# Moving the column sums of gamma*W2 from VectorE to TensorE, and beta's share from the layer's output to the residual, in an eight-core graph layer in float32

## The chip, the cores and the metric

The kernel runs on the 8 cores of one Trainium2 chip. Each core takes 16 of the 128 graphs, and nothing is exchanged between cores. The metric is the device time of the slowest core, in microseconds (us). TensorE is written PE, VectorE DVE, ScalarE ACT, GpSimd POOL and SyncE, which issues all transfers here, SP.

## What is computed

For each of 128 graphs with 128 nodes and 512 features, two hypergraph convolutions with a layer norm between them, then a residual and a final norm. The reference, cut to what matters:

```python
def hypergraph_conv(x, adj, W, b):
    H = (adj != 0).astype(x.dtype)
    w = adj.reshape(N, -1)[:, :C]                       # adj's first row
    xw = jnp.einsum('ncd,hd->nch', x, W)
    Dn = 1 / einsum('nce,ne->nc', H, w)                 # 0 where not > 0
    Be = 1 / H.sum(axis=1)                              # 0 where not > 0
    m = Be[:, :, None] * jnp.einsum('nce,nch->neh', H, xw)
    return Dn[:, :, None] * jnp.einsum('nce,neh->nch', H, m) + b

h = relu(hypergraph_conv(x, adj, W1, b1))               # 512 -> 1024
h = layer_norm(h, gamma, beta)
y = hypergraph_conv(h, adj, W2, b2)                     # 1024 -> 512
out = layernorm(x + (y + x))                            # eps 1e-5, no gain
```

The graph part is one 128x128 operator per graph, called G. With mu and rstd of the first norm, row by row, W2 already multiplied by gamma (W2g), the kernel uses

```
y = G ((h W2g - mu colsum(W2g)) rstd + beta W2) + b2
```

so it needs two vectors of 512: `cbb`, the column sums of gamma*W2, and `wbb`, the sum of beta*W2, each held in all 128 partitions.

## The kernel before

**Tiles and batches.** A core works in four batches (b = 0 to 3) of four graphs (g = 0 to 3, GB = 4), whose 4 x 128 columns stand side by side (COLS = 512). HT = 8 is the number of 128-row tiles of the hidden layer, DT = 4 that of the input. Every large product is made in three parts for accuracy: each factor is split into a high part in fp32r (ACT copies it) and the rest (DVE subtracts), and PE adds high*high, high*low and low*high in one bank. So `w2h`/`w2l`, `rh`/`rl`, `ath`/`atl`, `yh`/`yl` and `gth`/`gtl` are such pairs.

**Order of a batch.** PE: `hidden(b, ht)` for the 8 tiles (L335, L336, L340); within it the operator of the next batch (`operator(b + 1)`, L305). Then `project(b, i, ...)` for the four graphs (24 matmuls each: L463, L464, L465), with `transpose_operator(b + 1)` (L313) inside the first one, the norm's statistics (L403) inside the second, `aggregate_x(b + 1, i)` (L327) after each, and `aggregate_y` (L420, L421, L423) for one graph at a time in the one bank `p_agg`. ACT makes `relu` twice and the square per tile; DVE makes `rl`, the running sums, and the square's. After the last tile DVE makes the first norm's mean and variance (`first_norm`, L785 to L798), then for each graph of the batch `centre` (L809: product plus `cbb` times the negative mean), `normalised` (L819: times rstd plus `wbb`, into `ys`), ACT's copy `yh` (L630), DVE's `split_y` (L841), and after PE's `aggregate_y` the sum `add_residual` (L850, `t_sb`), whose end lets PE use `p_agg` for the next graph. POOL raises variances to -0.5.

**First batch.** SP loads adjacency, x, W1 in four parts, W2 in two halves (`load_w2`), the first half into `x_ring[1]`. ACT and DVE split W1 and W2 as they land, and between that DVE adds up both sums one tile of W2 at a time: `add_gamma(ht)` (L710, L714) into `centred[:, 0]`, four right after W1's last split and four after the last tile, and `add_beta(ht)` (L720, L724) into `wbb`. These are sums over the tiles only; `column_sums` (L383, L385) and `weight_beta` (L391, L393) then sum over the partitions by a product with a matrix of ones, each in a high and a low part (ACT L617, L619; DVE `split_sum`, L730), and ACT copies the banks out (`cbb` L621, `wbb` L623).

**Last batch.** Its last graph is made in two halves of 256 columns (`halved`): `shift_last` (L826, L829) prepares the shift, `normalised_half` (L835) makes `ys` from the bank in one instruction, and PE aggregates it in one part (L415).

**What sets the order.** Each engine runs its own program in the written order; semaphores named after what is ready tie them together. Nothing is planned or reordered. In all that follows, *the handover* is `aggregate_y` of graph 2 of the first batch (the third of PE's L420), after which PE begins batch 1.

Of the kernel before, what the change touches and what calls it, by code (L numbers as in the profile page):

```python
# [12 lines left out]
P = 128  # L13
CORES = 8

GB = 4
# [9 lines left out]
def adj_resnorm_kernel(nc, x, adjt, w1t, vectors, w2t, b2, out):  # L26
# [24 lines left out]
    with ExitStack() as ctx:  # L51
# [6 lines left out]
        def sem(name):  # L58
# [11 lines left out]
        vectors_sb = sb("vectors_sb", [P, 3, HT])  # L70
        b1c, gammac, betac = (vectors_sb[:, i] for i in range(3))
# [4 lines left out]
        neghalf = sb("neghalf", [P, GB])  # L76
# [6 lines left out]
        beht_w = sb("beht_w", [P, GB, P + 1])  # L83
# [4 lines left out]
        small = sb("small", [P, 14, GB])  # L88
# [13 lines left out]
        block_sums = sb("block_sums", [P, 2, GB * BLOCKS])  # L102
        row_sums = sb("row_sums", [P, 2, GB])
        own_sums = sb("own_sums", [P, 2 * GB, BLOCKS])
        fold = sb("fold", [P, P])
        own_block = sb("own_block", [P, BLOCKS])

        centred = sb("centred", [P, 2, DI])
        ys = sb("ys", [P, 2, DI])
# [3 lines left out]
        t_sb = sb("t_sb", [P, GB, DI])  # L113
        STATS = 6
# [9 lines left out]
        s_and_d = [acc[:, :HALF * (P + 1)].rearrange("p (g c) -> p g c", g=HALF) for acc in (p_prep, p_stat)]  # L124
# [16 lines left out]
        gamma_sum, beta_sum = centred[:, 0], wbb[:]  # L141
        sum_high, sum_low = ([part[:, i] for i in range(2)] for part in (yh, yl))
# [11 lines left out]
        ones_ready, consts_ready, ident_zeroed, ident_ready = (  # L154
            sem(n) for n in ("ones_ready", "consts_ready", "ident_zeroed", "ident_ready"))
# [4 lines left out]
        gamma_steps, colsum_done, cbb_ready = sem("gamma_steps"), sem("colsum_done"), sem("cbb_ready")  # L160
# [19 lines left out]
        centred_ready, shift_steps, ys_ready, yl_ready, t_ready = (  # L180
            sem(n) for n in ("centred_ready", "shift_steps", "ys_ready", "yl_ready", "t_ready"))
# [8 lines left out]
        BE_STEPS, D_STEPS, VAR1_STEPS, SUM_STEPS = 3, 7, 6, HT - 1  # L190
# [28 lines left out]
        def _(sp):  # L219
# [68 lines left out]
        def _(pe):  # L288
# [5 lines left out]
            def operator(b):  # L294

                pe.wait_ge(w_ready, b + 1)
# [82 lines left out]
            def column_sums():  # L379

                pe.wait_ge(ones_r_ready, 1)
                pe.wait_ge(sum_high_ready, 1)
                pe.matmul(p_agg[:], ones_r[:], sum_high[0], start=True, stop=False)  # L383
                pe.wait_ge(sum_low_ready, 1)
                pe.matmul(p_agg[:], ones_r[:], sum_low[0], start=False, stop=True).then_inc(colsum_done, 1)  # L385

            def weight_beta():

                pe.wait_ge(var1_steps, 1)
                pe.wait_ge(sum_high_ready, 2)  # L390
                pe.matmul(p_prep[:], ones_r[:], sum_high[1], start=True, stop=False)  # L391
                pe.wait_ge(sum_low_ready, 2)
                pe.matmul(p_prep[:], ones_r[:], sum_low[1], start=False, stop=True).then_inc(w2beta_done, 1)  # L393
# [12 lines left out]
            def aggregate_y(b, piece):  # L406
# [5 lines left out]
                if piece.halved:  # L412

                    pe.wait_ge(ys_ready, piece.n + 1)
                    pe.matmul(acc, gt[:, piece.g], ys[:, of_y, piece.cols], start=True, stop=True).then_inc(agg_done, 1)  # L415
# [10 lines left out]
            def between_terms(b, i, ht, first, last_batch):  # L426
# [7 lines left out]
                if (i, ht) == (2, 1) and first:  # L434
                    column_sums()
# [12 lines left out]
            def project(b, i, piece, first, last_batch):  # L448
# [8 lines left out]
                for ht in range(HT):  # L457
# [44 lines left out]
        def _(act):  # L502
# [93 lines left out]
            def body(b, first, last_batch):  # L596
# [458 lines left out]
```

## Time and profile before

| | us |
|---|---|
| median of 3 runs | 239.41 |
| fastest of them | 239.29 |
| profiled execution, its own time | 238.95 |
| span of its slowest core (5), first to last instruction | 237.4 |
| spans of the 8 cores | 235.5 to 237.4 |

The profiled execution's own time is 1.55 us more than the span of its slowest core. A matmul's record overlaps the next one's, so the distance of two starts is what one costs, not its length. In the timelines the columns are the start, the length, engine, line, operation, names and shapes, and in brackets how long the engine had sat idle and what ended that; rows with xN merge N instructions.

### The profile page before, as it was taken

How to read it: one execution, taken by the hardware profiler on the slowest of the kernel's cores; microseconds unless marked ns; L12 is line 12 of the kernel's file. 1: busy time of each engine (PE TensorE's matmuls, PEld its weight loads, DVE VectorE, ACT ScalarE, POOL GpSimd, SP SyncE). 2: the span in 40 equal slices, each digit the busy share in tenths (PEclk: the TensorE clock that was granted, in tenths of full speed). 3: DMA queues.
4: the chain of work that ended last, by engine and by line, in shares of the span. 5: the costliest groups of instructions: out<-in, count | busy, mean ns of one | idle time of the engine just before them, and what ended most of it. 6: DMA issues, size and time to landing. Idle time of an engine off the chain costs nothing.

```text
span 237.3 us, 3828 instructions; the slowest of 8 cores (235.5 to 237.4 us)
## 1 busy us (share of the span) xinstructions
PE 221.2 (93%) x1065; PEld 182.6 (77%) x1065; DVE 181.5 (76%) x374; ACT 111.5 (47%) x189; POOL 25.2 (11%) x42
## 2 busy tenths in 40 slices
PE   7799899599898999999999999999999999999980
PEld 6686688488687888888888888888888888888770
DVE  3487999998989689984875489966876479657782
ACT  2476989511323688621222778620232886601121
POOL 1000000001102320001021130001022230001022
PEclk9999999889999999999999999999999999999996
DMA  5999210500000002700600004000000004000012
GB/s 106 291 270 303 55 44 0 180 0 1 0 3 0 0 1 99 302 0 0 177 4 0 0 3 178 0 1 3 0 0 0 4 0 178 0 3 0 0 71 107
DMA packets 6180, 14.15 MB, mean 60 GB/s; under 512 B 528, under 2 KB 528, under 8 KB 5776
## 3 DMA queue, kind: packets, MB, share of 16 engines
q1 hardware_dynamic: 6160, 13.91, 18.5%
q8 instruction: 9, 0.15, 0.2%
q14 instruction: 11, 0.09, 0.1%
HBM read 9.71 MB, written 4.19 MB: 59 GB/s over the span
## 4 chain that ended last, share of the span: by engine, by line
PE 61%; DVE 16%; issue 9%; DMA 6%; ACT 3%; SPq 2%; DVEq 1%; POOLq 0%; POOL 0%; ACTq 0%
PE p_main L336 9%; PE p_main L335 9%; PE p_main L340 9%; DMA x_sb<-w2t 6%; PE p_main L463 6%; PE p_main L465 6%; PE p_main L464 6%; PE p_at L327 3%; DVE w2l L704 2%; DVE ys L819 2%; PE p_stat L464 2%; PE p_stat L465 2%; PE p_stat L463 2%; DVE rl L896 1%; DVE sums L752 1%
## 5 line engine op out<-in xcount | busy, mean ns | idle before, releaser
L335 PE MATMUL p_main<-ath,w1h 128*128 128x512 f32 x128 | 51.1, 399 | 1.5 <-ACT rr L566 1.5
L336 PE MATMUL p_main<-ath,w1l 128*128 128x512 f32 x128 | 50.5, 395 | 0.0
L340 PE MATMUL p_main<-atl,w1h 128*128 128x512 f32 x128 | 49.9, 395 | 0.0
L463 PE MATMUL p_main<-w2h,rh 128*128 128x512 f32 x96 | 39.6, 413 | 0.0
L464 PE MATMUL p_main<-w2l,rh 128*128 128x512 f32 x96 | 38.5, 401 | 0.0
L465 PE MATMUL p_main<-w2h,rl 128*128 128x512 f32 x96 | 38.5, 401 | 0.0
L896 DVE TENSOR_TENSOR rl<-rr,rh 128x512 fp32r<-128x512 f32 x32 | 22.0, 687 | 11.4 <-ACT rr L566 11.0
L335 PEld LDWEIGHTS p_main<-ath,w1h 128*128 128x128 f32 x128 | 24.1, 188 | 7.4 <-issue 1.9
L630 ACT ACTIVATE yh<-ys 128x512 fp32r<-128x512 f32 x15 | 9.5, 632 | 40.7 <-DVE ys L819 40.7
L340 PEld LDWEIGHTS p_main<-atl,w1h 128*128 128x128 f32 x128 | 24.1, 188 | 5.7
L336 PEld LDWEIGHTS p_main<-ath,w1l 128*128 128x128 f32 x128 | 24.1, 188 | 5.4
L561 ACT ACTIVATE rh<-p_main,vectors_sb 128x512 fp32r<-128x512 f32 x32 | 21.8, 680 | 10.6 <-PE p_main L340 10.5
L542 ACT ACTIVATE ath<-p_at 128x512 fp32r<-128x512 f32 x16 | 9.5, 595 | 28.5 <-PE p_at L327 28.5
L465 PEld LDWEIGHTS p_main<-w2h,rl 128*128 128x128 f32 x96 | 18.5, 192 | 4.4
L566 ACT ACTIVATE rr<-p_main,vectors_sb 128x512 f32<-128x512 f32 x32 | 21.7, 679 | 0.0
L570 ACT ACTIVATE rq<-rr 128x512 f32<-128x512 f32 x32 | 20.3, 633 | 2.9
L463 PEld LDWEIGHTS p_main<-w2h,rh 128*128 128x128 f32 x96 | 18.5, 192 | 3.9 <-issue 0.2
L464 PEld LDWEIGHTS p_main<-w2l,rh 128*128 128x128 f32 x96 | 18.5, 192 | 3.8
L995 POOL TENSOR_TENSOR small<-small,neghalf 128x1 f32<-128x1 f32 x16 | 12.1, 755 | 84.3 <-DVE small L865 84.3
L574 ACT ACTIVATE t_sb<-t_sb,small 128x512 f32<-128x512 f32 x15 | 12.2, 810 | 15.6 <-POOL small L998 15.6
L327 PEld LDWEIGHTS p_at<-gt,x_sb 128*128 128x128 f32 x128 | 16.4, 191 | 2.7 <-issue 1.5
L327 PE MATMUL p_at<-gt,x_sb 128*128 128x128 f32 x128 | 16.8, 276 | 1.1 <-DVE atl L695 1.1
(125 smaller groups left out, 338.3 us busy)
## 6 DMA issues: line engine op xcount, KB each, us to landing
x_sb<-x SPq DMA_DIRECT2D x3, 1024.0 KB, 6.3
out<-t_sb SPq DMA_DIRECT2D x3, 1024.0 KB, 4.3
adjt_sb<-adjt SPq DMA_DIRECT2D x4, 256.0 KB, 4.5
x_sb<-x SPq DMA_DIRECT2D x2, 512.0 KB, 7.0
resid<-w1t SPq DMA_DIRECT2D x2, 512.0 KB, 10.8
x_sb<-w2t SPq DMA_DIRECT2D x1, 1024.0 KB, 14.8
t_sb<-w2t SPq DMA_DIRECT2D x1, 1024.0 KB, 9.6
out<-t_sb SPq DMA_DIRECT2D x4, 256.0 KB, 2.5
```

The lines of the kernel that those rows point to most:

```text
L327: last = pe.matmul(p_at[dt % 2][:, g * P:(g + 1) * P], x_ring[b % 2][:, dt, g], gt[:, g], start=True, stop=True)
L335: pe.matmul(p_main[ht % MAIN][:], w1h[:, dt, cols], ath[:, dt], start=dt == 0, stop=False)
L336: pe.matmul(p_main[ht % MAIN][:], w1l[:, dt, cols], ath[:, dt], start=False, stop=False)
L340: last = pe.matmul(p_main[ht % MAIN][:], w1h[:, dt, cols], atl[:, dt], start=False, stop=dt == DT - 1)
L463: pe.matmul(acc, rh[:, ht, rows], w2h[:, ht, piece.cols], start=ht == 0, stop=False)
L464: pe.matmul(acc, rh[:, ht, rows], w2l[:, ht, piece.cols], start=False, stop=False)
L465: last = pe.matmul(acc, rl[:, ht, rows], w2h[:, ht, piece.cols], start=False, stop=ht == HT - 1)
L561: act.activation(rh[:, ht], p_main[ht % MAIN][:], ACT.Relu, bias=bias).then_inc(rh_ready, 1)
L566: act.activation(rr[:, ht % RS], p_main[ht % MAIN][:], ACT.Relu, bias=bias).then_inc(r_ready, 1)
L570: act.activation(rq[:, ht % RS], rr[:, ht % RS], ACT.Square).then_inc(q_ready, 1)
L574: act.activation(t_sb[:, g], t_sb[:, g], ACT.Identity, bias=bias2[:, g:g + 1], scale=rstd2[:, g:g + 1]).then_inc(norm_ready, 1)
L896: dve.tensor_tensor(rl[:, ht], rr[:, ht % RS], rh[:, ht].bitcast(F32), ALU.subtract)\
```

## The change

`add_gamma` and the split of its sum are gone. Instead, behind every one of the 8 steps of the first graph's product (`project` with i = 0 in the first batch), PE multiplies the matrix of ones with `w2h[:, ht]` and with `w2l[:, ht]` into `p_agg`; the 16 products add up to the column sums of gamma*W2, and `column_sums` with its 2 matmuls is gone. `wbb` is no longer added to `y` but goes through the operator by hand: since G(1 wbb) is the row sum of G times `wbb`, `operator` gets one more column of ones (`beht_w` of 130 columns), `scale_operator` two small products that give the row sums `g_sums`, and `add_beta_term` adds `g_sums` times `wbb` to the residual of each graph. With that `normalised` is gone: ACT makes `yh` from `centred` with rstd as its scale, `split_y` becomes a scalar_tensor_tensor that multiplies too, and `ys` is left only as `ys_last` for the last graph. `scale_operator` now folds `above` into `drec` for all four graphs first. Last, the small tensors are allocated behind the large ones.

```diff
-        gamma_sum, beta_sum = centred[:, 0], wbb[:]
-        sum_high, sum_low = ([part[:, i] for i in range(2)] for part in (yh, yl))
+        beta_sum = wbb[:]
+        sum_high, sum_low = spare[:, 0], spare[:, 1]
...
-        BE_STEPS, D_STEPS, VAR1_STEPS, SUM_STEPS = 3, 7, 6, HT - 1
+        BE_STEPS, D_STEPS, VAR1_STEPS, SUM_STEPS = 3, 9, 6, HT - 1
...
-                    sp.wait_ge(gamma_steps, HT // 2)
...
+                if b == 0:
+                    pe.wait_ge(ones_column_ready, 1)
...
+            def add_column_sums(ht):
+
+                if ht == 0:
+                    pe.wait_ge(ones_r_ready, 1)
+                pe.matmul(p_agg[:], ones_r[:], w2h[:, ht], start=ht == 0, stop=False)
+                last = pe.matmul(p_agg[:], ones_r[:], w2l[:, ht], start=False, stop=ht == HT - 1)
+                if ht == HT - 1:
+                    last.then_inc(colsum_done, 1)
...
-                if (i, ht) == (2, 1) and first:
-                    column_sums()
...
+                    if i == 0 and first:
+                        add_column_sums(ht)
...
-                    act.wait_ge(gamma_steps, HT)
-                    act.activation(sum_high[0], gamma_sum, ACT.Copy).then_inc(sum_high_ready, 1)
-                    act.wait_ge(beta_steps, HT)
-                    act.activation(sum_high[1], beta_sum, ACT.Copy).then_inc(sum_high_ready, 1)
                     act.wait_ge(colsum_done, 1)
                     act.activation(cbb[:], p_agg[:], ACT.Copy).then_inc(cbb_ready, 1)
+                    act.wait_ge(beta_steps, HT)
+                    act.activation(sum_high, beta_sum, ACT.Copy).then_inc(sum_high_ready, 1)
                     act.wait_ge(w2beta_done, 1)
                     act.activation(wbb[:], p_prep[:], ACT.Copy).then_inc(wbb_ready, 1)
...
-                        act.wait_ge(ys_ready, piece.n + 1)
-                        act.activation(yh[:, piece.n % 2], ys[:, piece.n % 2], ACT.Copy).then_inc(yh_ready, 1)
+                        if i == 0:
+                            act.wait_ge(rstd1_ready, b + 1)
+                        if piece.n > 1:
+                            act.wait_ge(agg_done, piece.n - 1)
+                        act.wait_ge(centred_ready, piece.n + 1)
+                        act.activation(yh[:, piece.n % 2], centred[:, piece.n % 2], ACT.Copy,
+                                       scale=rstd1[:, piece.g:piece.g + 1]).then_inc(yh_ready, 1)
...
-                last_graphs = halves[1]
-                dve.wait_ge(d_steps, n + D_STEPS - 1)
-                dve.tensor_tensor(drec[:, last_graphs], drec[:, last_graphs], above[:, last_graphs], ALU.mult)\
-                   .then_inc(d_steps, 1)
+                dve.wait_ge(d_steps, n + 6)
+                dve.tensor_tensor(drec, drec, above, ALU.mult).then_inc(d_steps, 1)
...
+                dve.wait_ge(d_steps, n + 7)
+                for half, graphs in enumerate(halves):
+                    dve.tensor_tensor(g_sums[:, b % 2, graphs], s_and_d[half][:, :, P + 1], drec[:, graphs], ALU.mult)\
+                       .then_inc(d_steps, 1)
...
-            def normalised(b, piece):
-                if b == 0 and piece.g == 0:
+            def add_beta_term(b, g):
+
+                if b == 0 and g == 0:
                     dve.wait_ge(wbb_ready, 1)
...
+                dve.wait_ge(resid_ready, GB * b + g + 1)
+                dve.wait_ge(d_steps, D_STEPS * (b + 1))
+                dve.scalar_tensor_tensor(resid[:, g], wbb[:], g_sums[:, b % 2, g:g + 1], resid[:, g],
+                                         ALU.mult, ALU.add).then_inc(resid_full, 1)
...
-                dve.scalar_tensor_tensor(centred[:, 1], cbb[:], shift1[:, g:], wbb[:], ALU.mult, ALU.add)\
-                   .then_inc(shift_steps, 1)
+                dve.wait_ge(yh_ready, GB * NB - 2)
+                dve.wait_ge(yl_ready, GB * NB - 2)
+                dve.tensor_scalar(centred[:, 1], cbb[:], shift1[:, g:], None, ALU.mult).then_inc(shift_steps, 1)
...
-                    normalised(b, piece)
-
...
                     split_y(piece)
+                    add_beta_term(b, i)
...
                     normalised_half(half)
+                    add_beta_term(b, half.g)
                     graph_statistics(second)
```

**Place one: PE, in the first graph's product** (batch 0, i = 0, steps ht = 3 and 4; between them, L313, the transposes of the next batch's operator). Before:

```order
L463 MATMUL p_main<-w2h,rh 128x512
L464 MATMUL p_main<-w2l,rh 128x512
L465 MATMUL p_main<-w2h,rl 128x512
L313 MATMUL p_prep<-ident,g_sb 128x128 x2
L313 MATMUL p_stat<-ident,g_sb 128x128 x2
L463 MATMUL p_main<-w2h,rh 128x512
L464 MATMUL p_main<-w2l,rh 128x512
L465 MATMUL p_main<-w2h,rl 128x512
```

After (L467 to L469 are the product, L318 the transposes, L388 and L389 the new matmuls with ones):

```order
L467 MATMUL p_main<-w2h,rh 128x512
L468 MATMUL p_main<-w2l,rh 128x512
L469 MATMUL p_main<-w2h,rl 128x512
L388 MATMUL p_agg<-w2h,ones_r 128x512
L389 MATMUL p_agg<-w2l,ones_r 128x512
L318 MATMUL p_prep<-ident,g_sb 128x128 x2
L318 MATMUL p_stat<-ident,g_sb 128x128 x2
L467 MATMUL p_main<-w2h,rh 128x512
L468 MATMUL p_main<-w2l,rh 128x512
L469 MATMUL p_main<-w2h,rl 128x512
L388 MATMUL p_agg<-w2h,ones_r 128x512
L389 MATMUL p_agg<-w2l,ones_r 128x512
```

Two matmuls with ones stand behind each step, ahead of the transposes and behind them.

**Place two: DVE, from the end of the first norm to the second graph's low part, first batch.** Before:

```order
L730 TENSOR_TENSOR yl<-centred,yh 128x512
L724 SCALAR_TENSOR_TENSOR wbb<-t_sb,vectors_sb,wbb 128x512 x2
L743 SCALAR_TENSOR_TENSOR resid<-x_sb,b2b 128x512
L730 TENSOR_TENSOR yl<-wbb,yh 128x512
L743 SCALAR_TENSOR_TENSOR resid<-x_sb,b2b 128x512
L809 SCALAR_TENSOR_TENSOR centred<-cbb,small,p_main 128x512
L743 SCALAR_TENSOR_TENSOR resid<-x_sb,b2b 128x512
L819 SCALAR_TENSOR_TENSOR ys<-centred,small,wbb 128x512
L695 TENSOR_TENSOR atl<-p_at,ath 128x512
L841 TENSOR_TENSOR yl<-ys,yh 128x512
L809 SCALAR_TENSOR_TENSOR centred<-cbb,small,p_main 128x512
L819 SCALAR_TENSOR_TENSOR ys<-centred,small,wbb 128x512
```

After:

```order
L727 SCALAR_TENSOR_TENSOR wbb<-t_sb,vectors_sb,wbb 128x512 x2
L746 SCALAR_TENSOR_TENSOR resid<-x_sb,b2b 128x512
L733 TENSOR_TENSOR spare<-wbb,spare 128x512
L746 SCALAR_TENSOR_TENSOR resid<-x_sb,b2b 128x512
L814 SCALAR_TENSOR_TENSOR centred<-cbb,small,p_main 128x512
L746 SCALAR_TENSOR_TENSOR resid<-x_sb,b2b 128x512
L708 TENSOR_TENSOR atl<-p_at,ath 128x512
L847 SCALAR_TENSOR_TENSOR yl<-centred,small,yh 128x512
L824 SCALAR_TENSOR_TENSOR resid<-wbb,g_sums,resid 128x512
L814 SCALAR_TENSOR_TENSOR centred<-cbb,small,p_main 128x512
L708 TENSOR_TENSOR atl<-p_at,ath 128x512
L847 SCALAR_TENSOR_TENSOR yl<-centred,small,yh 128x512
```

The split of gamma's sum and `normalised` (`ys`) are gone, `split_y` is a scalar_tensor_tensor, and an instruction on `resid` stands behind each `split_y`.

**Place three: DVE, the last batch, from the last piece of statistics of graph 1 to the second half of graph 3.** Before:

```order
L856 BN_STATS bns<-t_sb 128x6
L835 SCALAR_TENSOR_TENSOR ys<-p_at,small,centred 128x256
L861 BN_AGGR mean_var<-bns 128x2
L865 TENSOR_SCALAR small<-mean_var 128x1
L850 TENSOR_TENSOR t_sb<-p_agg,resid 128x512
L850 TENSOR_TENSOR t_sb<-p_prep,resid 128x256
L856 BN_STATS bns<-t_sb 128x6 x2
L861 BN_AGGR mean_var<-bns 128x2
L835 SCALAR_TENSOR_TENSOR ys<-p_at,small,centred 128x256
```

After:

```order
L862 BN_STATS bns<-t_sb 128x6
L839 SCALAR_TENSOR_TENSOR ys_last<-p_at,small,centred 128x256
L824 SCALAR_TENSOR_TENSOR resid<-wbb,g_sums,resid 128x512
L867 BN_AGGR mean_var<-bns 128x2
L871 TENSOR_SCALAR small<-mean_var 128x1
L856 TENSOR_TENSOR t_sb<-p_agg,resid 128x512
L856 TENSOR_TENSOR t_sb<-p_prep,resid 128x256
L862 BN_STATS bns<-t_sb 128x6 x2
L867 BN_AGGR mean_var<-bns 128x2
L839 SCALAR_TENSOR_TENSOR ys_last<-p_at,small,centred 128x256
```

An instruction on `resid` stands behind the first `normalised_half` and ahead of everything that comes after it.

## Rows read from the trace of the kernel before

**Rows 1.** The page, part 1: busy time, share and count of each engine.
```profile
PE 221.2 (93%) x1065; PEld 182.6 (77%) x1065; DVE 181.5 (76%) x374; ACT 111.5 (47%) x189; POOL 25.2 (11%) x42
```

**Rows 2.** Windows of core 5 (engines' busy us, clock, DMA share), a middle batch.
```profile
80.00:130.00 50.00, 50.00 (x240) 41.34 (x239) 38.10 (x80) 24.04 (x42) 6.10 (x8) 1.00 0.23 69
```

**Rows 3.** Waits of TensorE, core 5: total us, times, longest us.
```profile
PE p_prep L313 <- DVE g_sb L677: 2.8, 2, 2.3
PE p_agg L420 <- DVE t_sb L850: 1.2, 2, 0.7
PE p_at L327 <- DVE atl L695: 1.1, 1, 1.1
```

**Rows 4.** Timeline of core 5, ScalarE, around the landing of W2.
```profile
20.85 1.96 ACT L556 ACTIVATE w2h<-x_sb,vectors_sb 128x512 fp32r<-128x512 f32 x3 [1.53 <-DMA x_sb<-w2t]
...
23.28 0.67 ACT L566 ACTIVATE rr<-p_main,vectors_sb 128x512 f32<-128x512 f32 x1
```

**Rows 5.** Timeline of core 5, VectorE, the same stretch.
```profile
21.55 2.46 DVE L714 SCALAR_TENSOR_TENSOR centred<-x_sb,vectors_sb,centred 128x512 f32<-128x512 f32 x3
24.05 0.69 DVE L896 TENSOR_TENSOR rl<-rr,rh 128x512 fp32r<-128x512 f32 x1
```

**Rows 6.** Timeline of core 5, VectorE, scale_operator(1).
```profile
43.11 0.17 DVE L668 RECIPROCAL small<-small 128x2 f32<-128x2 f32 x1
43.38 0.16 DVE L671 TENSOR_TENSOR small<-small 128x2 f32<-128x2 f32 x1
43.49 0.73 DVE L677 TENSOR_SCALAR g_sb<-p_prep,small 128x128 f32<-128x128 f32 x2
```

**Rows 7.** Timeline of core 5, TensorE, the first and second graph's product.
```profile
44.36 0.41 PE L313 MATMUL p_prep<-ident,g_sb 128*128 128x128 f32 x2 [2.32 <-DVE g_sb L677]
...
45.14 0.39 PE L464 MATMUL p_main<-w2l,rh 128*128 128x512 f32 x1
45.37 0.40 PE L465 MATMUL p_main<-w2h,rl 128*128 128x512 f32 x1
...
48.97 1.05 PE L327 MATMUL p_at<-gt,x_sb 128*128 128x128 f32 x8
...
54.76 0.30 PE L403 MATMUL p_prep<-block_sums,fold 128*128 128x32 f32 x2
```

**Rows 8.** Windows of core 4 (engines' busy us, clock), around the same gap.
```profile
42.00:44.00 2.00, 0.12 (x1) 0.15 (x2) 1.82 (x11) 0.79 (x3) 0.00 (x0) 1.00 0.89 294
44.00:48.00 4.00, 4.00 (x13) 3.22 (x13) 4.00 (x8) 2.17 (x5) 0.00 (x0) 0.57 0.25 98
```

**Rows 9.** Timeline of core 5, VectorE, before and after the first norm.
```profile
51.09 0.71 DVE L714 SCALAR_TENSOR_TENSOR centred<-t_sb,vectors_sb,centred 128x512 f32<-128x512 f32 x1
...
56.17 0.18 DVE L785 TENSOR_TENSOR own_sums<-p_prep,own_block 128x32 f32<-128x32 f32 x1
...
57.68 0.69 DVE L730 TENSOR_TENSOR yl<-centred,yh 128x512 fp32r<-128x512 f32 x1
```

**Rows 10.** Timeline of core 5, VectorE, the first batch's graphs.
```profile
63.20 0.74 DVE L819 SCALAR_TENSOR_TENSOR ys<-centred,small,wbb 128x512 f32<-128x512 f32 x1
63.86 0.68 DVE L695 TENSOR_TENSOR atl<-p_at,ath 128x512 fp32r<-128x512 f32 x1
64.77 0.69 DVE L841 TENSOR_TENSOR yl<-ys,yh 128x512 fp32r<-128x512 f32 x1 [0.23 <-ACT yh L630]
...
66.22 0.75 DVE L819 SCALAR_TENSOR_TENSOR ys<-centred,small,wbb 128x512 f32<-128x512 f32 x1
...
73.44 0.68 DVE L850 TENSOR_TENSOR t_sb<-p_agg,resid 128x512 f32<-128x512 f32 x1
```

**Rows 11.** Timeline of core 5, VectorE, the last batch.
```profile
216.12 0.69 DVE L841 TENSOR_TENSOR yl<-ys,yh 128x512 fp32r<-128x512 f32 x1 [0.83 <-ACT yh L630]
...
226.57 0.47 DVE L835 SCALAR_TENSOR_TENSOR ys<-p_at,small,centred 128x256 f32<-128x256 f32 x1
...
229.59 0.48 DVE L835 SCALAR_TENSOR_TENSOR ys<-p_at,small,centred 128x256 f32<-128x256 f32 x1
```

More of the change, by code:

```diff
@@ L113, in adj_resnorm_kernel @@
         t_sb = sb("t_sb", [P, GB, DI])
+        vectors_sb = sb("vectors_sb", [P, 3, HT])
+        b1c, gammac, betac = (vectors_sb[:, i] for i in range(3))
+        neghalf = sb("neghalf", [P, GB])
+        beht_w = sb("beht_w", [P, GB, P + 2])
+        small = sb("small", [P, 14, GB])
+        g_sums = sb("g_sums", [P, 2, GB])
+        block_sums = sb("block_sums", [P, 2, GB * BLOCKS])
+        row_sums = sb("row_sums", [P, 2, GB])
+        own_sums = sb("own_sums", [P, 2 * GB, BLOCKS])
+        own_block = sb("own_block", [P, BLOCKS])
         STATS = 6
@@ L377, in first_hidden @@
                         aggregate_x(0, dt + 2)
[L379 to L385, printed above, removed]
+            def add_column_sums(ht):
[5 more added lines that the diff above has]
+                    last.then_inc(colsum_done, 1)
             def weight_beta():
                 pe.wait_ge(var1_steps, 1)
[L390 to L393, printed above, removed]
+                pe.wait_ge(sum_high_ready, 1)
+                pe.matmul(p_prep[:], ones_r[:], sum_high, start=True, stop=False)
+                pe.wait_ge(sum_low_ready, 1)
+                pe.matmul(p_prep[:], ones_r[:], sum_low, start=False, stop=True).then_inc(w2beta_done, 1)
             def statistics(b, last_batch):
@@ L412, in aggregate_y @@
                 if piece.halved:
-                    pe.wait_ge(ys_ready, piece.n + 1)
-                    pe.matmul(acc, gt[:, piece.g], ys[:, of_y, piece.cols], start=True, stop=True).then_inc(agg_done, 1)
+                    pe.wait_ge(ys_ready, piece.n - (GB * NB - 1) + 1)
+                    pe.matmul(acc, gt[:, piece.g], ys_last[:, piece.cols], start=True, stop=True).then_inc(agg_done, 1)
                     return
@@ L661, in scale_operator @@
                 n = D_STEPS * b
+                if b > 1:
+                    dve.wait_ge(resid_full, GB * (b - 1))
                 for half, graphs in enumerate(halves):
@@ L840, in split_y @@
                 dve.wait_ge(yh_ready, piece.n + 1)
-                dve.tensor_tensor(yl[:, piece.n % 2], ys[:, piece.n % 2], yh[:, piece.n % 2].bitcast(F32),
-                                  ALU.subtract).then_inc(yl_ready, 1)
+                if piece.n > 1:
+                    dve.wait_ge(agg_done, piece.n - 1)
+                dve.scalar_tensor_tensor(yl[:, piece.n % 2], centred[:, piece.n % 2], rstd1[:, piece.g:piece.g + 1],
+                                         yh[:, piece.n % 2].bitcast(F32), ALU.mult, ALU.subtract).then_inc(yl_ready, 1)
             def add_residual(b, piece):
@@ L881, in _ @@
             dve.wait_ge(consts_loaded, 16)
-            for ht in range(HT // 2):
-                add_gamma(ht)
             split_w2_after = {0: (0, 1), 1: (2, 3), 3: (4,), 4: (5,), 6: (6, 7)}
@@ L923, in body @@
                 if first:
-                    for ht in range(HT // 2, HT):
-                        add_gamma(ht)
                     add_beta(4)
```

60 lines of the change are left out of this document (18 added, 42 removed).

## The prediction, made before the changed kernel ran

> **What bounds the kernel now.** I read the page first, then windows, TensorE's waits, and the timelines around those waits. The page gives PE 221 us of a span of 237.4 [rows 1], and in a middle batch PE is busy 50.00 of 50 us, DVE 38 [rows 2]. What DVE saves there is worth nothing, and the change gives PE nothing to do there but one more column in four small matmuls. So only the stretches with waits of PE count, and those are few [rows 3]: 2.8 us for the operator's transposes (2.3 of it at one place of the first batch), 1.1 for `atl`, 1.2 in two waits for `t_sb`, the longest 0.7. That longest one is the handover, and the other 0.5 stands in the last batch. The time is therefore the sum of three: up to the handover, then PE without a break, then the end.
>
> The first part begins with the landing of W2: ACT sat idle 1.53 us for it [rows 4], and ends with DVE's `t_sb` of graph 1, started at 73.44 [rows 10], for which PE waits 0.7. From `rl` at 24.05 on [rows 5] DVE runs with hardly a pause, and it is DVE that sets the handover. This is the stretch from which the change takes 8 additions and a subtraction. The question is whether they were what DVE was late with.
>
> **The first four additions of gamma.** They run from W2's landing to 21.55 + 2.46 = 24.01. But the next instruction, `rl` at 24.05, needs ACT's `rr`, which ends at 23.28 + 0.67 = 23.95 [rows 4, 5], behind three splits of W2 that stay. These four filled a wait exactly. Gain: 0 to 0.05, taken as 0.
>
> **`scale_operator`.** Two dependent small instructions stand 0.27 apart (43.11 to 43.38), and `g_sb` now starts 0.11 after the last of them [rows 6]. After the change it needs that product, then two more small ones behind it: 0.27 + 0.08 + 0.1 = 0.45 instead of 0.11, so 0.35 later, in each batch. At the very start the 0.35 disappears in ACT's 1.53 us of waiting for W2; in batches 1 and 2 in DVE's 12 us of idle time [rows 2]. In the first batch it moves PE's transposes from 44.36 to 44.7 and all of DVE's work up to the norm's sums.
>
> **The 16 matmuls with ones.** One costs 0.23 (45.14 to 45.37) [rows 7]; net of the two that go, TensorE gets 14, 3.2 us. Eight stand ahead of the transposes: 1.85 us, inside a wait of 2.3 [rows 3]. Free. Eight stand behind: 1.85 more. The last twelve matmuls of the first product, 2.8 us at 0.23, with the transposes 0.5, took from 44.36 to 48.97, 4.6 us, so 1.3 were waits for DVE's `w2l` and `rl` [rows 7]. PE comes later to those, and they are then ready (0.35 late at most), so these 1.3 are filled. 0.35 + 1.85 - 1.3 = 0.9 us later at the end of the first product. The statistics matmul goes from 54.76 to about 55.7.
>
> **The second four additions of gamma.** They and the first two of beta begin at 51.09, and the first norm begins at 56.17 [rows 9]. Now two additions of beta remain, 1.6 us, from about 51.4 to 53. But the first norm needs the statistics: 55.7 + 0.3 + 0.1 = 56.1. So DVE idles 3 us and the norm begins where it did. Gain: 0 (bounds: 0.1 later, if the matmuls cost a little more, and 0.9 earlier, if PE fills nothing but waits).
>
> **From the first norm to the handover.** Now DVE is alone in line, and I count its list, place two. An instruction of 512 columns with two tensors costs 0.6 to 0.66 (63.20 to 63.86) [rows 10]. Removed: the split of gamma's sum at 57.68 [rows 9], 0.6; `normalised` of graphs 0 to 2, 2.0; their waits for `centre` (66.22 starts 0.1 behind its end, where others overlap by 0.07), 0.3 in all. Added: `add_beta_term` of graphs 0 to 2, 2.0; the multiplication in `split_y`, 0.06 each, 0.2. Waits: before, 0.23 for ACT's copies at `yl` [rows 10] and elsewhere about the same, 0.8 in all. After: ACT copies beta's sum only when it is complete, so its split waits 0.3; and on ACT the copy of `wbb`, whose matmuls stand where they stood in PE's order, is ahead of `yh` of graph 0, so that `yl` waits 0.5 although `centred` is ready; with the two later ones 1.15. Sum: -2.9 + 2.2 + 0.35 = **-0.35 to -0.45 us**; I take -0.45, as `yl`'s waits may shrink. Bounds: -1.5, if ACT's copy is never waited for, and +0.3, if each is waited for by the 0.83 of the last batch [rows 11].
>
> Does PE get there in time? It is 0.9 late after the first product, wins at least 0.5 where `column_sums` stood, and finds `atl` of graph 0 ready, as `centre` is 0.6 earlier and `normalised` no longer ahead of it: its wait of 1.1 goes [rows 3]. So it is 0.7 early, and it had 0.7 to spare: it waits at the handover about 1.0 to 1.3 us. DVE still sets it.
>
> **The clock.** In core 4 PE was busy 0.12 of the 2 us before 44, and the clock granted from 44 to 48 was 0.57, so mostly 1.2 GHz [rows 8]. It cost nothing, since DVE set the handover. In the changed kernel the gap is 2.3 - 1.85 + 0.35 = 0.8 us; either the clock stays or it falls with the new matmuls in it. The Trainium skill ("TensorE: Matmul & The Clock Gate", HAM oscillation) says that a stretch without matmuls makes the gate fall back to half, so that the work behind it starts cold. By that rule the trace agrees on core 4, and a filled gap speaks for the change; it would alter the sum only through rival 2.
>
> **The last batch.** The same exchange, without `wbb` in ACT's way. `yl` of graph 0 started at 216.12 after 0.83 of waiting [rows 11]; now ACT's copy follows `centre` at once, and it starts at about 215.0. Each graph then gives back 0.66 for its beta term, so `t_sb` of graph 0 comes 0.9 to 1.0 earlier, PE's wait of 0.5 goes, and the first half's `normalised_half` starts 1.0 before 226.57. Behind it comes the fourth beta term, 0.66, in front of everything. The second half's, at 229.59 before, is then 1.0 - 0.66 = 0.35 earlier by DVE and 0.6 by PE's product. What follows it is unchanged. I take **-0.4**, bounds -0.6 and +0.66.
>
> **Allocation.** The moved tensors hold the same data; nothing in the rows prices an address. What could change is W2's landing, which the whole first part hangs on one for one. The cores' spans, 235.5 to 237.4, show what different landings and chance make of one program; I keep 0.5 to each side.
>
> **Sum.** -0.45 - 0.4 = -0.85 against the profiled execution's 238.95: 238.1. That execution lay 0.46 below the median of the runs, 239.41, and the measure is the median: 239.41 - 0.85 = **238.5 us**.
>
> **Rivals.**
> 1. *All the removed work shows.* DVE is the engine without a pause from 24 to 57 us; if it sets the pace at both places where the additions stood, 8 of them at some 0.75 and the split give 6.5 us: 232.9. Against it stand ACT's `rr`, 0.1 us before `rl` [rows 4, 5], and the statistics, which PE reaches 0.9 later [rows 7, 9].
> 2. *PE becomes the bound of the first batch.* If the clock falls as in core 4 [rows 8], the 20 matmuls behind the transposes lose 0.43 x 4 = 1.7 us, against 1.0 to 1.3 to spare: the handover is 0.4 to 0.7 later than forecast, 239.0. Against it: the gap is a third of before's. It decides once PE is more than 1.3 us later at the handover than I count.
> 3. *Slower: the fourth beta term on the last stretch.* It stands between the two halves' `normalised_half`. If the first of these starts no earlier than 226.57, because ACT's scaled copy waits for POOL's rstd and DVE then waits as before, the second starts 0.66 late, and by the same cause the handover wins nothing: 239.41 + 0.66 = 240.1. For it: DVE was without a pause from 226.57 to 229.59 [rows 11]. The point from which it decides is a gain of less than 0.66 at the first half.
> 4. *The addresses matter* in a way that no row shows, in either direction, up to some us.
>
> **How the numbers follow.** The forecast has 0.68, rival 1 0.04, rival 2 0.12, rival 3 0.12, rival 4 0.04. The forecast's own bounds are 238.5 less 1.2 (handover without waits, end -0.6) and plus about 0.9. To hold 8 in 10 the range takes in rivals 2 and 3 and the 0.5 of the landing: 236.9 to 240.1. A change of 2%, 4.8 us, is about what a measurement of this kernel can tell from none. Faster by more than that: rival 1 and a part of rival 4, 0.05; slower by more: a part of rival 4 and what I have not seen, 0.03; within: 0.92.
>
> **What would show it.** In the changed kernel's trace: no wait of PE for `w2l` or `rl` in the first product; DVE idle about 3 us for the statistics; PE's wait for `atl` gone and that at the handover longer, over 1 us; the handover 0.45 nearer to ACT's first `rr` than before; no wait of PE in the last batch for `t_sb`; DVE on the beta term while the last half's product ends. It would be wrong if DVE does not wait for the statistics, if PE does not wait at the handover, or if the middle batches show idle PE.

## The result and the profile after

The changed kernel takes **235.73 us** (median of 4 runs, 235.12 to 236.32) against 239.35 of the kernel before beside it (median of 4; the fastest 239.02). The ratio is 0.985, 95% interval [0.982, 0.989]: some 3.5 us faster, less than the 2% that count as a difference. One run of the kernel before, 260.9 us, was disturbed and is left out of the ratio. The prediction was 238.5, its range reached down to 236.9: the time lies below it. The profiled execution took 235.12 us; its slowest core is 4, with a span of 233.6.

The page after, part 1, against [rows 1]:

```profile
PE 219.3 (94%) x1079; PEld 183.7 (79%) x1079; DVE 175.8 (75%) x375; ACT 111.9 (48%) x188; POOL 24.5 (10%) x42
```

TensorE has 14 instructions more and is busy 1.9 us *less*. No term of the prediction made PE's work shorter, so that is the first thing to explain. Its waits after, core 4, against [rows 3]:

```profile
PE p_agg L426 <- DVE t_sb L856: 1.9, 2, 1.4
...
PE p_prep L318 <- DVE g_sb L691: 1.5, 2, 0.8
PE p_main L340 <- ACT rr L572: 1.3, 1, 1.3
PE p_stat L421 <- DVE ys_last L839: 1.2, 1, 1.2
```

The longest wait for the transposes shrank from 2.3 to 0.8, the one for `atl` is gone (under 0.1 is left), and the one at the handover went from 0.7 to 1.4, all much as predicted. Against the prediction, PE still waits 0.43 us for `t_sb` in the last batch, the rest of the 1.9. The surprise is a middle batch, the same window as [rows 2], core 4:

```profile
80.00:130.00 50.00, 50.00 (x245) 42.09 (x244) 38.55 (x83) 23.73 (x41) 6.05 (x9) 1.00 0.19 69
```

PE is busy throughout, at the same clock of 1.00, and gets 245 instructions done where it got 240. One of them must cost less. The hidden layer after, core 4:

```profile
82.64 0.39 PE L345 MATMUL p_main<-atl,w1h 128*128 128x512 f32 x1
...
84.00 0.39 PE L345 MATMUL p_main<-atl,w1h 128*128 128x512 f32 x1
```

and before, core 5, the same matmul:

```profile
82.58 0.40 PE L340 MATMUL p_main<-atl,w1h 128*128 128x512 f32 x1
...
83.98 0.40 PE L340 MATMUL p_main<-atl,w1h 128*128 128x512 f32 x1
```

Each pair spans six distances: 1.36 us after, 1.40 before. Over all cores and both large products, from 76 to 205 us, the mean distance of two matmuls of 512 columns is 227 ns in the hidden layer and 228 in `project`, against 233 in both before. Of the some 520 of them between the handover and the last batch's first `centre`, 288 are the hidden layer's: 288 x 6.2 ns and 230 x 4.7 ns are 2.9 us.

**Where the time went.** Three distances, medians of the 8 cores. Within one kernel most cores agree on them to 0.05 us, far better than on the spans, which also hold the landing of W2. In kernels with the old code some cores come up to 1.4 us later to the handover, in e1, below, four of the eight by 0.1 to 1.4; there the first column is good to a tenth or so.

| us | ACT's first `rr` to the handover | handover to the first `centre` of the last batch | that `centre` to the second `normalised_half` |
|---|---|---|---|
| before | 51.10 | 138.89 | 16.30 |
| after | 50.46 | 136.10 | 16.45 |
| difference | -0.64 | **-2.79** | +0.15 |
| predicted | -0.45 | 0 | -0.4 |

The sum, -3.3, is the gain but for 0.2. The middle, for which I had predicted nothing, holds most of it.

### The profile page after: what moved, and what is told of

The parts are those of the page before. It is cut to its first block, busy times and chain, and to the rows that moved or that the text cites. A ratio compares the mean times of both kernels' runs of the same rounds, so it can differ in the third digit from the quotient of the medians.

```text
span 233.6 us, 3900 instructions; the slowest of 8 cores (231.4 to 233.6 us)
## 1 busy us (share of the span) xinstructions
PE 219.3 (94%) x1079; PEld 183.7 (79%) x1079; DVE 175.8 (75%) x375; ACT 111.9 (48%) x188; POOL 24.5 (10%) x42
## 4 chain that ended last, share of the span: by engine, by line
PE 68%; DVE 11%; issue 6%; DMA 6%; ACT 3%; SPq 2%; POOL 1%; DVEq 1%; POOLq 0%; ACTq 0%
PE p_main L341 9%; PE p_main L345 9%; PE p_main L340 9%; PE p_main L467 8%; PE p_main L469 8%; PE p_main L468 8%; DMA x_sb<-w2t 6%; PE p_at L332 4%; ACT yh L638 2%; PE p_stat L467 2%; PE p_stat L469 2%; PE p_stat L468 2%; DVE resid L824 1%; PE p_agg L426 1%; DVE w2l L717 1%
## 5 line engine op out<-in xcount | busy, mean ns | idle before, releaser
L340 PE MATMUL p_main<-ath,w1h 128*128 128x512 f32 x128 | 50.5, 395 | 1.3 <-ACT rr L572 1.3
L341 PE MATMUL p_main<-ath,w1l 128*128 128x512 f32 x128 | 49.9, 390 | 0.0
L345 PE MATMUL p_main<-atl,w1h 128*128 128x512 f32 x128 | 49.3, 390 | 0.0
L467 PE MATMUL p_main<-w2h,rh 128*128 128x512 f32 x96 | 38.6, 402 | 0.0
L469 PE MATMUL p_main<-w2h,rl 128*128 128x512 f32 x96 | 37.5, 391 | 0.0
L468 PE MATMUL p_main<-w2l,rh 128*128 128x512 f32 x96 | 37.4, 390 | 0.0
L638 ACT ACTIVATE yh<-centred,small 128x512 fp32r<-128x512 f32 x15 | 10.8, 722 | 33.4 <-POOL small L1009 17.7
L469 PEld LDWEIGHTS p_main<-w2h,rl 128*128 128x128 f32 x96 | 18.0, 188 | 3.9
L467 PEld LDWEIGHTS p_main<-w2h,rh 128*128 128x128 f32 x96 | 18.1, 188 | 3.6 <-issue 0.2
L997 POOL TENSOR_TENSOR small<-small,neghalf 128x1 f32<-128x1 f32 x16 | 11.1, 695 | 82.8 <-DVE small L871 82.8
L1009 POOL TENSOR_TENSOR small<-small,neghalf 128x4 f32<-128x4 f32 x4 | 4.6, 1146 | 119.7 <-DVE small L801 119.7
```

The source lines that it names most:

```text
L340: pe.matmul(p_main[ht % MAIN][:], w1h[:, dt, cols], ath[:, dt], start=dt == 0, stop=False)
L341: pe.matmul(p_main[ht % MAIN][:], w1l[:, dt, cols], ath[:, dt], start=False, stop=False)
L345: last = pe.matmul(p_main[ht % MAIN][:], w1h[:, dt, cols], atl[:, dt], start=False, stop=dt == DT - 1)
L467: pe.matmul(acc, rh[:, ht, rows], w2h[:, ht, piece.cols], start=ht == 0, stop=False)
L468: pe.matmul(acc, rh[:, ht, rows], w2l[:, ht, piece.cols], start=False, stop=False)
L469: last = pe.matmul(acc, rl[:, ht, rows], w2h[:, ht, piece.cols], start=False, stop=ht == HT - 1)
```

## Experiments

### Allocation or code?

**e1: the kernel before with the small tensors behind the large ones.**

```diff
-        vectors_sb = sb("vectors_sb", [P, 3, HT])
-        neghalf = sb("neghalf", [P, GB])
...
-        small = sb("small", [P, 14, GB])
...
         t_sb = sb("t_sb", [P, GB, DI])
+        vectors_sb = sb("vectors_sb", [P, 3, HT])
+        neghalf = sb("neghalf", [P, GB])
...
```

> The kernel before with only its small tensors allocated behind the large ones; the program is otherwise the same. After the change the distance of two 512-column matmuls in the middle batches fell from 0.233 to 0.228 us, which over some 620 of them is the 3.1 us that the forecast lacks. Theory A (the addresses do it): 0.228 here too, and about 3 us less than the kernel before, 236.3. Theory B (the changed instructions of ScalarE and VectorE beside the matmuls do it: no ys, a scaled yh): 0.233 and the time of before, within 0.3 us.

**e2: the changed kernel with the old order of tensors.** The same lines the other way.

> The changed kernel with the small tensors back where they were allocated before; nothing else differs. Theory A: matmuls 0.233 us apart, and only what the forecast counted is left, about 0.8 to 1.0 us less than the kernel before (238.4). Theory B: 0.228 us apart, and the changed kernel's 235.7.

| | us, beside before | ratio, 95% | to handover | middle | last batch |
|---|---|---|---|---|---|
| e1 | 236.84, 239.25 | 0.9905 [0.9876, 0.9934] | 51.17 | 136.06 | 16.41 |
| e2 | 239.0, 239.25 | 0.9999 [0.9978, 1.002] | 50.73 | 138.97 | 16.46 |

A middle batch of e2, core 3, and below it of e1, core 1:

```profile
80.00:130.00 50.00, 50.00 (x241) 41.33 (x240) 37.62 (x82) 22.88 (x40) 6.28 (x9) 1.00 0.19 69
```

```profile
80.00:130.00 50.00, 50.00 (x245) 42.10 (x244) 38.82 (x83) 24.61 (x43) 6.14 (x9) 1.00 0.23 69
```

The middle follows the allocation and not the code. With the old code the order in which tensors are declared is worth 2.4 us by itself (expected were 3; the three distances give 2.65), with the new code 3.15 by the distances. The whole change to the computation, without it, is worth nothing that can be measured. I had expected 0.8 to 1.0 from e2. Its three distances sum to -0.13 (-0.37, +0.08, +0.16), which the interval, half a microsecond to each side, can't tell from nothing.

### Which property of the addresses?

Per partition, and modulo 512 bytes, the four weight tensors lay at 128 before and `ath`, `atl`, `rh`, `rl` at 0; after, all lie at 128. One operand of each large product is of the first kind and one of the second. **e3** puts 128 bytes ahead of `ath` alone, in the kernel before; **e4** puts 384 ahead of everything, which moves both kinds and keeps their distance; **e9** shifts `ath` and `atl` and not `rh` and `rl`; **e10** makes the distance 256.

```diff
+        gap = sb("gap", [P, 32])       # e3, e9; e10: [P, 96]
         ath = sb("ath", [P, DT, COLS], F32R)
         atl = sb("atl", [P, DT, COLS], F32R)
         RS = 4
+        gap2 = sb("gap2", [P, 96])     # e9 only
         rr = sb("rr", [P, RS, COLS])
```

```diff
+        gap = sb("gap", [P, 96])       # e4 only
         w1h = sb("w1h", [P, DT, DH], F32R)
```

> The kernel before with a gap of 128 bytes per partition ahead of ath, so that ath, atl, rr, rh, rl, rq and sums start 128 bytes past a multiple of 512 as the weights do (they started on one), and everything behind moves by 128 too. Theory A1 (the place of the matmuls' two operands to one another counts): 0.228 us apart, about 3 us less. Theory A2 (what counts is where the tensors of VectorE and ScalarE behind them lie, or that no tensor starts at an odd 32 bytes): 0.233, the time of before.

> The kernel before with a gap of 384 bytes per partition ahead of all tensors: every address moves by the same amount, the places to one another stay. Theory A1 (places to one another): 0.233 us apart, the time of before. Theory A3 (absolute alignment counts; the weights now start on a multiple of 512, ath and rh no longer): another distance than 0.233, in either direction.

> The kernel before with 128 bytes of gap ahead of ath and 384 ahead of rr, so that ath and atl lie as the weights do modulo 512 (128) and rr, rh, rl, rq, sums where they lay before (0). Theory A1 (each product hangs on its own two operands): the hidden layer's matmuls stand 0.226 to 0.228 us apart, those of the projection 0.233. Theory A5 (what lies where for VectorE's and ScalarE's tensors rr, rq and sums counts): no change in either.

> The kernel before with 384 bytes of gap ahead of ath: ath, rr, rh and the rest now lie at 384 modulo 512, 256 away from the weights at 128. Theory A1 in its plain form (equal places modulo 512 are the fast case): 0.230 us or more apart. Theory A6 (only the distance of 128 is bad, equality is nothing special): 0.226 to 0.228, as fast as in the changed kernel.

| | weights; `ath`, `atl`; `rh`, `rl` (bytes mod 512) | hidden layer, ns | `project`, ns | us, beside before | ratio, 95% |
|---|---|---|---|---|---|
| before | 128; 0; 0 | 233.1 | 232.5 | | |
| e3 | 128; 128; 128 | 227.4 | 228.1 | 236.82, 239.25 | 0.9893 [0.9877, 0.991] |
| e4 | 0; 384; 384 | 233.1 | 232.5 | 239.4, 239.25 | 1.0004 [0.9985, 1.0022] |
| e9 | 128; 128; 0 | 227.2 | 232.5 | 237.47, 239.04 | one run |
| e10 | 128; 384; 384 | 227.3 | 228.1 | 236.81, 239.04 | one run |

An unused tensor of 128 bytes per partition makes the kernel before 2.4 us faster. e4 shows that the absolute place doesn't matter, e9 that each product hangs on its own two operands, and e10, against the plain form of the theory, that 256 bytes are as good as 0. The direction doesn't matter either: before, the streamed operand lies 128 bytes short of the loaded one in the hidden layer and 128 past it in `project`. Six distances of e9, core 1, in the hidden layer and in `project`:

```profile
82.26 0.39 PE L342 MATMUL p_main<-atl,w1h 128*128 128x512 f32 x1
...
83.62 0.39 PE L342 MATMUL p_main<-atl,w1h 128*128 128x512 f32 x1
...
102.09 0.39 PE L467 MATMUL p_main<-w2h,rl 128*128 128x512 f32 x1
...
103.49 0.39 PE L467 MATMUL p_main<-w2h,rl 128*128 128x512 f32 x1
```

1.36 and 1.40 us in one kernel. So a distance of 128 bytes between the loaded and the streamed operand costs 5 to 6 ns per matmul on the mean, and 0 and 256 don't.

The mean hides a pattern. From 84 to 90 us, in the hidden layer, the starts of the kernel before alternate on every core: 229 ns from one matmul to the next, then 237 or 238, then 229 again. In the changed kernel every one of these distances is 226 or 227 ns, on every core. The alternation does not follow the tile: it passes through the high and low parts and through the four tiles of the input, and it starts anew behind the operator's matmuls (L305).

**e5 and e6: rows of 2048 + 64 or + 32 bytes**, on e1's allocation, so that each 128x512 tile of `ath`, `atl`, `rh` and `rl` has another distance.

```diff
-        ath = sb("ath", [P, DT, COLS], F32R)
-        atl = sb("atl", [P, DT, COLS], F32R)
+        ath, atl = (sb(n, [P, DT, COLS + 16], F32R)[:, :, :COLS] for n in ("ath", "atl"))
```

> The kernel of e1_before_small_behind with each tile of ath, atl, rh and rl followed by 64 bytes of nothing, so that tile k of each starts 64 k bytes further past the weights' place modulo 512 (ath 0, 64, 128, 192; atl 256 to 448; rh and rl 0 to 448). Theory A1 (the places modulo 512 of the streamed and the loaded operand to one another): matmuls 0.228 us apart where the difference is 0 and 0.233 where it is 384 for the streamed w2h against rh, as before the change, or 384 for ath against w1h; the values between are what the run is for. Theory A4 (it was never the pair, but that ath and rh start on a multiple of 512, which no difference describes): 0.233 only at the tile that starts on a multiple of 512, whichever operand it is.

> As e5_sweep_64 with 32 bytes behind each tile (ath 0 to 96, atl 128 to 224, rh 0 to 224, rl 256 to 480 past the weights' place modulo 512). Theory A1: odd multiples of 32 lie between their neighbours of the sweep in 64s. Theory A4: no tile but those on a multiple of 512 shows 0.233.

One run each: e5 237.71 and e6 238.42 us, beside 238.67. The mean distances are 232.2 and 231.4 ns in e5 (hidden layer, `project`), 231.2 and 232.0 in e6, between the two levels. Neither theory describes the single matmuls: by their place in the loop the hidden layer's lie on the mean between 226 and 237 ns, much the same from one hidden tile to the next, by no rule that I found.

### Were the gamma additions worth nothing?

**e11: the changed kernel with all eight additions of gamma back on DVE**, their sum unused.

```diff
...
+            for ht in range(HT // 2):
+                add_gamma(ht)
...
                 sum_blocks(b, 1)
                 if first:
+                    for ht in range(HT // 2, HT):
+                        add_gamma(ht)
                     add_beta(4)
                     add_beta(5)
```

> The changed kernel with VectorE's eight additions of gamma back at their two old places; the sum isn't used. The prediction's step (the additions filled waits, first for W2 and ScalarE, then for the statistics): the handover stays 50.46 us behind the start of ScalarE's first rr, within 0.1, or 0.3 later where four additions of 3.2 us no longer quite fit into a wait of 3.1. Rival 1 of the prediction (all removed work shows): 3 to 6 us later.

235.93 us (one run, beside 239.04), and the handover at 50.47, after 50.46. The first norm in e11 (core 0) and in the changed kernel (core 4):

```profile
51.93 3.28 DVE L728 SCALAR_TENSOR_TENSOR centred<-t_sb,vectors_sb,centred 128x512 f32<-128x512 f32 x4
55.13 1.60 DVE L738 SCALAR_TENSOR_TENSOR wbb<-t_sb,vectors_sb,wbb 128x512 f32<-128x512 f32 x2
56.65 0.18 DVE L799 TENSOR_TENSOR own_sums<-p_prep,own_block 128x32 f32<-128x32 f32 x1
```

```profile
51.44 1.56 DVE L727 SCALAR_TENSOR_TENSOR wbb<-t_sb,vectors_sb,wbb 128x512 f32<-128x512 f32 x2
56.12 0.19 DVE L788 TENSOR_TENSOR own_sums<-p_prep,own_block 128x32 f32<-128x32 f32 x1 [3.11 <-PE p_prep L409]
```

Without the four additions DVE idles 3.11 us for the statistics; with them the norm begins within 0.04 us of the same place, 32.69 after the first `rr` against 32.65. 6 us of work taken from the engine that never paused bought nothing. (e11's last batch is 0.35 longer than after's: the third `yl` waits 0.99 us instead of 0.63, though ACT's copy comes as early behind `centre`; why stays open.)

### What do the beta terms cost?

**e7: in batches 1 to 3 the four beta terms go ahead of and just behind the first norm**, where DVE has time, and not into the chain of the graphs.

```diff
                     residual(b, 2)
+                    add_beta_term(b, 0)
+                    add_beta_term(b, 1)
                 first_norm(b)
...
+                if not first:
+                    add_beta_term(b, 2)
+                    add_beta_term(b, 3)
...
-                    add_beta_term(b, i)
+                    if first:
+                        add_beta_term(b, i)
...
                     normalised_half(half)
-                    add_beta_term(b, half.g)
```

> The changed kernel with the beta terms of batches 1 to 3 moved out of the graphs' loop: two ahead of the first norm, where VectorE waits 1.8 us for the statistics, two behind the last residual, where it waits 0.6 for ScalarE. Theory T (the beta terms behind split_y and the fourth behind normalised_half are what kept the last batch from winning): PE's wait of 0.43 for t_sb in the last batch goes, the second normalised_half starts 0.7 to 0.9 earlier after the first centre, and the time falls by about 0.8 us, to 234.9. Theory U (POOL's rstd and ScalarE's scaled copy set that chain): within 0.2 of the changed kernel's time.

234.13 us beside 238.67, ratio 0.9806 [0.9787, 0.9825]; the second `normalised_half` comes 15.32 after `centre`, 1.13 earlier. PE's wait for it is 0.7 instead of 1.2, and the one for `t_sb` in the last batch is gone. This is theory T; under theory U nothing would have moved.

**e8: e7, and DVE's idle 3 us of the first batch filled** with the four residuals and one step of beta's sum.

```diff
                     add_beta(5)
+                    for g in range(GB):
+                        residual(b, g)
+                    add_beta(6)
...
                 first_norm(b)
                 if first:
-                    add_beta(6)
                     add_beta(7)
-                    residual(b, 0)
-                    split_sum()
-                    residual(b, 1)
                 centre(b, of_batch[0])
-                residual(b, 2 if first else 3)
-                if not first:
+                if first:
+                    split_sum()
+                else:
+                    residual(b, 3)
                     add_beta_term(b, 2)
                     add_beta_term(b, 3)
...
-                    if first and i == 1:
-                        residual(b, GB - 1)
```

> e7_beta_terms_early, and in the first batch the four residuals and one addition of beta moved ahead of the first norm, into the 3.1 us in which VectorE of the changed kernel waits for the statistics. If the freed time was simply in the wrong place, PE's wait of 1.44 us at the handover goes and nothing takes its place: 1.4 us less than e7, about 233.5. Rival: the handover hangs on ScalarE's copy of wbb and on the splits of the next batch's first product, and at most 0.5 us is won.

233.36 us beside 238.67, ratio 0.978 [0.9757, 0.9804], the fastest of all. The handover is at 49.86: 0.6 earlier than after, not 1.4. DVE and ACT of its core 1:

```profile
59.52 0.68 DVE L708 TENSOR_TENSOR atl<-p_at,ath 128x512 fp32r<-128x512 f32 x1
63.23 0.75 DVE L847 SCALAR_TENSOR_TENSOR yl<-centred,small,yh 128x512 fp32r<-128x512 f32 x1 [3.03 <-ACT yh L638]
...
61.92 0.60 ACT L627 ACTIVATE wbb<-p_prep 128x512 f32<-128x512 f32 x1 [3.11 <-PE p_prep L399]
62.42 0.71 ACT L638 ACTIVATE yh<-centred,small 128x512 fp32r<-128x512 f32 x1
```

The 3 us of waiting have only moved: `yh` stands behind ACT's copy of `wbb`, and that behind PE's product with ones, whose place in PE's order is fixed.

**e12: e8, with `yh` of graph 0 ahead of ACT's copy of `wbb`**, and the first batch's beta terms one graph later.

```diff
-                    act.wait_ge(w2beta_done, 1)
-                    act.activation(wbb[:], p_prep[:], ACT.Copy).then_inc(wbb_ready, 1)
...
                                        scale=rstd1[:, piece.g:piece.g + 1]).then_inc(yh_ready, 1)
+                    if first and i == 0:
+                        act.wait_ge(w2beta_done, 1)
+                        act.activation(wbb[:], p_prep[:], ACT.Copy).then_inc(wbb_ready, 1)
...
```

> e8_fill_the_wait with ScalarE's copy of wbb behind its first yh, and the beta terms of the first batch one graph later. In e8 VectorE waited 3.03 us for that yh, which stood behind the copy of wbb, which waits for the matmuls with ones. If that was what took back the freed time, the wait of VectorE goes and PE's 1.17 us at the handover with it: 1.0 to 1.2 us less than e8, about 232.3. If PE's own work or another wait sets the handover, the same time as e8, within 0.3.

233.98 us beside 239.04, ratio 0.9783 [0.9739, 0.9827]: no better than e8, and not the 232.3 expected. The handover is 0.38 earlier, at 49.48. Of PE's waits at the handover 0.8 us is left, and it is still DVE that PE waits for (core 6):

```profile
PE p_agg L426 <- DVE t_sb L857: 0.8, 1, 0.8
```

```profile
64.55 0.69 DVE L709 TENSOR_TENSOR atl<-p_at,ath 128x512 fp32r<-128x512 f32 x1 [1.59 <-ACT ath L548]
...
68.36 0.69 DVE L857 TENSOR_TENSOR t_sb<-p_agg,resid 128x512 f32<-128x512 f32 x1 [1.79 <-PE p_agg L429]
...
72.15 0.75 DVE L825 SCALAR_TENSOR_TENSOR resid<-wbb,g_sums,resid 128x512 f32<-128x512 f32 x1
73.08 0.69 DVE L857 TENSOR_TENSOR t_sb<-p_agg,resid 128x512 f32<-128x512 f32 x1 [0.17 <-DVE resid L825]
```

DVE's wait of 3.03 us is gone, but it now idles 1.59 us for ACT's `ath`, which stands behind the copy of `wbb`, and 1.79 for PE's `aggregate_y` of graph 0. Last comes graph 1's beta term, for which its `t_sb` waits. Whether an earlier beta term would bring the handover forward, no run shows.

## Why the prediction was wrong

**The step that failed is "Allocation": "nothing in the rows prices an address".** I took it as nothing and kept 0.5 for the landing of W2; it is worth -2.8 us in the middle (e1, e2, e3). The rows could not price it, since a trace of one allocation holds one value, but the diff moved tensors that PE reads, and 520 matmuls turn every ns of one into half a microsecond. "What could change is W2's landing" was the error: the operands of the product that fills the span could change too. Rival 4 named it, with 0.04; its chance was too small. Both ends of the range were worked out from waits and the landing, none from the price of a matmul. (The forecast's own upper bound was added up wrong too: its two terms can rise by 0.75 and 1.06, together 1.8 and not 0.9. It did not decide.)

**The last batch** was taken as -0.4 and is +0.15, inside its bounds. Its rows after, core 4, against [rows 11]:

```profile
209.86 1.02 POOL L1009 TENSOR_TENSOR small<-small,neghalf 128x4 f32<-128x4 f32 x1 [19.60 <-DVE small L801]
...
210.03 0.75 DVE L814 SCALAR_TENSOR_TENSOR centred<-cbb,small,p_main 128x512 f32<-128x512 f32 x1 [0.32 <-DVE small L801]
...
211.99 0.75 DVE L847 SCALAR_TENSOR_TENSOR yl<-centred,small,yh 128x512 fp32r<-128x512 f32 x1 [0.62 <-ACT yh L638]
...
215.06 0.75 DVE L847 SCALAR_TENSOR_TENSOR yl<-centred,small,yh 128x512 fp32r<-128x512 f32 x1 [0.99 <-ACT yh L638]
215.72 0.75 DVE L824 SCALAR_TENSOR_TENSOR resid<-wbb,g_sums,resid 128x512 f32<-128x512 f32 x1
...
217.19 0.68 DVE L856 TENSOR_TENSOR t_sb<-p_agg,resid 128x512 f32<-128x512 f32 x1
...
223.04 0.47 DVE L839 SCALAR_TENSOR_TENSOR ys_last<-p_at,small,centred 128x256 f32<-128x256 f32 x1
223.42 0.74 DVE L824 SCALAR_TENSOR_TENSOR resid<-wbb,g_sums,resid 128x512 f32<-128x512 f32 x1
...
226.49 0.45 DVE L839 SCALAR_TENSOR_TENSOR ys_last<-p_at,small,centred 128x256 f32<-128x256 f32 x1
```

Before, core 5:

```profile
213.27 0.75 DVE L809 SCALAR_TENSOR_TENSOR centred<-cbb,small,p_main 128x512 f32<-128x512 f32 x1 [0.25 <-DVE small L798]
...
219.15 0.69 DVE L841 TENSOR_TENSOR yl<-ys,yh 128x512 fp32r<-128x512 f32 x1 [0.83 <-ACT yh L630]
...
220.75 0.68 DVE L850 TENSOR_TENSOR t_sb<-p_agg,resid 128x512 f32<-128x512 f32 x1
```

Counted from `centre`, the first `yl` is 0.9 earlier than before (1.96 for 2.85), where I counted 1.1. I said that ACT's copy follows `centre` at once; it also needs rstd, which POOL delivers at 210.88, 0.1 behind the end of `centre`, and with a scale it costs 0.72 us, not 0.63. The second `yl` still has 0.85 of it. But `t_sb` of graph 0, which I let come 0.9 to 1.0 earlier, has only 0.3: from the second `yl` to it DVE now needs 2.13 us for 1.60, since the second beta term (215.72) stands there. The first half comes 13.01 after `centre` instead of 13.30: 0.3 won where I counted 1.0. The fourth beta term, 0.66 in front of everything, turns that into a loss. The waits of `yl`, 0.62, 0.99 and 0.63, add up to 2.2, before to 2.1, so it was not in them that the rest was lost. Rival 3 thus had the step right (a gain under 0.66 at the first half, then the fourth term) and gave it the wrong reason, POOL's rstd: e7 leaves ACT's copy and POOL as they are and moves only the beta terms, and the first half comes 1.37 earlier, the second 1.13. Of its two parts only this one came true; the handover did win.

**Right, by the rows after and the runs:** the first four additions of gamma (`rl` starts 0.78 behind the start of ACT's `rr`, before 0.77) and the second four (DVE idle 3.11, the norm 32.65 behind the first `rr`, where the predicted 56.1 was 32.8); `g_sb` 0.41 behind the product instead of 0.11, so 0.30 for 0.35; PE's waits for `w2l`, `rl` and `atl` gone; DVE still setting the handover, though PE's wait of 1.44 is a little over the 1.0 to 1.3. The handover came 0.64 earlier for 0.45. e2 splits that: 0.37 by the code, 0.27 by the allocation. 0.18 of the latter is explained: the first norm now waits for PE's statistics, so faster matmuls bring it forward (32.65 behind the first `rr`, e2 32.83).

**The clock** (rival 2) did not fall. Core 4 after, where [rows 8] had 0.57:

```profile
44.00:46.00 2.00, 1.28 (x7) 1.03 (x8) 2.00 (x6) 1.78 (x4) 0.00 (x0) 1.00 1.00 342
46.00:48.00 2.00, 2.00 (x11) 1.61 (x10) 2.00 (x4) 1.18 (x3) 0.00 (x0) 1.00 0.40 149
```

PE was busy 1.28 of the 2 us and stayed at full speed (2.4 GHz), as on all eight cores. Before, the clock fell on five of them; on the other three (0, 3 and 5) PE waited just as long there, 2.3 to 2.4 us, and it stayed at 1.00. The Trainium skill's rule cited in the prediction ("TensorE: Matmul & The Clock Gate", HAM oscillation) is on stretches without matmuls: the five cores before agree with it, the three show that such a gap did not always bring the clock down, and filled it kept the clock everywhere. Rival 1 is refuted by e11.

Without the allocation the sum would have been 238.5 by my count and is 239.0 by e2. So the forecast of 0.85 won by the code missed as well, nearly all of it in the last batch: the handover gave 0.37 for 0.45, the last batch lost 0.16 for a gain of 0.4.

**What stays open:** why 128 bytes cost time, why most of it falls on every second matmul, and the rule for steps of 32 and 64 bytes.

## What to carry to other kernels

When a change declares, drops or resizes a tensor, work out for every long run of matmuls where its two operands then lie to each other, and measure the new allocation with the old code as its own experiment; here that alone gave 2.4 of the 3.5 us, and the new code without it gave nothing that could be measured. Work taken from a busy engine is worth only the wait that stands behind it: look for what the next instruction needs besides, and where a step is added to a chain that ends the program, ask first whether it can stand earlier (e7, 1.1 us for moving it).

## What the runs showed of the hardware

- The distance of two fp32r matmuls of 512 columns depends on where the loaded and the streamed operand lie to each other in a partition: 227 to 228 ns at a distance of 0 or 256 bytes modulo 512, 233 ns at 128, at the same granted clock of 1.00. Undisturbed, the distances are 226 and 227 ns at 0, and 229 and 237 to 238 in turn at 128. The Trainium skill ("TensorE: Matmul & The Clock Gate", Back-to-back issue gap) gives about 216 ns for the isolated gap at 512 columns and about 131 ns sustained for a stream of weight loads and matmuls, as here. The traces lie 5% above the first at the better distance and 8% at the other, and nowhere near the second; for these products the measured distances hold.
- An ACT copy of 128x512 with a scale per partition took some 722 ns (L638), a copy of the same size without one 633 ns (L630 before).
